# The down projection of a SwiGLU block by the 7-product 2x2 scheme

### What does this kernel compute?

```python
# x: [128, 32, 512], float32; 4096 tokens in all
x = x + ffn0(conv0(x))                   # 512-point convolution, base + mixture of 8 adapters
z = x @ W.T + b + (x @ A[id].T) @ B[id].T    # per-sample adapters, rank 16
gate_eff = gate_w * (gate_su @ gate_sv)  # [1792, 512], scales of rank 4
up_eff   = up_w   * (up_su @ up_sv)      # [1792, 512]
down_eff = down_w * (down_su @ down_sv)  # [512, 1792]
a = z @ gate_eff.T
b = z @ up_eff.T
x = x + (silu(a) * b) @ down_eff.T
```

### What does the change do?

Down too is computed by the seven products: the 14 chunks of the hidden values form seven pairs (two row blocks by two token halves), and each of the seven products j runs over the seven pairs p, one step i = 7 j + p with six matmuls. VectorE makes the sums of hidden blocks in place: t3 and t2 at the end of each pair, t1 in the first seven steps of down, t4 in steps 21 to 27. Sums of the products go through `u2d` and `u3d`, and partly into the residual tiles ahead of the last products. Down's weight blocks are combined and split once, during the pairs of group 0 (`split_down_pair`: per pair four 256-column sums and remainders of 512, 256 and 1024 columns on VectorE; the roundings are ScalarE's `plain_high` and `combined_high`, sent after the first two tiles of the pair), and stored split in DRAM; each group's down loads them from there into `wdn`, two products deep. The buffer `raw` is gone: gate and up tiles are loaded straight into the slots of `w_r` once these are free, and split there. Tiles 0 to 2 of a group are split in its unit stage, tiles 3 to 6 in its first pair.

```diff
-TILES = PAIRS * PRODS + 2 * CH
-ROUNDS = TILES // PRODS
+TILES = PAIRS * PRODS
+STEPS = PRODS * PAIRS
+PLAIN, COMBINED = (0, 4, 5), (1, 2, 3, 6)
+W_PARTS = ((0, 2), (2, 4), (4, 6), (6, 7))
+DN_PARTS = ((0, 4), (4, 7))
...
+XT_STEPS = (8, 9, 10, 11, 25, 26, 27, 29)
+AT_STEPS = (14, 19, 32, 38)
+BG_STEPS = (16, 33)
...
+        def hidden(g, row, half, p):
+            return act32[g % 2][:, HOME[row, half], p]
+        def hidden_source(g, i):
+            j, p = divmod(i, PAIRS)
+            return (hidden(g, 0, 0, p), hidden(g, 0, 0, p), t2s[:, p], hidden(g, 0, 1, p),
+                    hidden(g, 1, 0, p), t2s[:, p], hidden(g, 1, 1, p))[j]
...
+            def load_tiles(g, r, part):
+                j0, j1 = W_PARTS[part]
+                if r:
+                    wait_tile_used(sp, TILES * g + PRODS * (r - 1) + j1 - 1)
+                elif g:
+                    sp.wait_ge(dn_used, STEPS * (g - 1) + (STEPS - 3, STEPS, STEPS - 7, STEPS - 7)[part])
+                sp.dma_start(w_r[:, j0:j1, 1].bitcast(F32),
+                             ws_d[r, :, j0:j1].rearrange("p j m n -> p j (m n)")).then_inc(w_in[part], 16)
+            def load_down_tiles(g, j, part):
+                p0, p1 = DN_PARTS[part]
+                if j >= 2:
+                    sp.wait_ge(dn_used, STEPS * g + PAIRS * (j - 2) + p1)
+                else:
+                    wait_tile_used(sp, TILES * (g + 1) - PRODS + ((1, 3), (5, 6))[j][part])
+                sp.dma_start(wdn[:, j % 2, p0:p1].rearrange("p q s n -> p q (s n)").bitcast(F32), wdr_d[j, :, p0:p1]
+                             ).then_inc(wd_in[j % 2][part], 16)
...
                 for u in (2, 3):
                     hm_high(g, u)
                     bg_high(g, u)
-                if g == 0:
-                    for q in range(3):
-                        w_high(q)
+                for q in range(3):
+                    w_high(TILES * g + q)
                 z_copy(g, 1, 0)
                 z_high(g, 4)
                 z_copy(g, 1, 1)
                 z_high(g, 5)
-                if g == 0:
-                    for q in range(3, PRODS - 1):
-                        w_high(q)
                 z_copy(g, 1, 2)
                 z_copy(g, 1, 3)
                 for n in range(6, len(ZORD)):
                     z_high(g, n)
...
+            def act_high(g, i):
+                j, p = divmod(i, PAIRS)
+                if i < 3:
+                    wait(act, mul_done, 4 * PAIRS * (g + 1) - (0, 3, 2)[i] if i else 0)
+                    if g == 0 and i == 1:
+                        act.wait_ge(dw_out, 80 * PAIRS)
                 else:
-                    wait_tile_used(act, TILES * g + PAIRS * PRODS + a - 3)
...
+                    act.wait_ge(dn_used, STEPS * g + i - 2)
+                if j in (1, 2, 3, 5):
+                    act.wait_ge({1: t1_made, 2: t2_made, 3: t3_made, 5: t4_made}[j], PAIRS * g + p + 1)
+                else:
+                    act.wait_ge(mul_done, 4 * (PAIRS * g + p) + {0: 1, 4: 3, 6: 2}[j])
+                high(act_r[i % 3][:, 0], hidden_source(g, i)).then_inc(act_hi, 1)
...
             def pair(g, p):
                 n = PAIRS * g + p
                 q = TILES * g + PRODS * p
                 last = p == PAIRS - 1
+                if g == 0 and p:
+                    plain_high(p)
                 act.wait_ge(prod_done, 14 * n + 2)
                 act.wait_ge(z_split, 14 * (g + 1))
                 wait(act, mul_done, 4 * n - 1)
                 act.activation(s1[:], BA[:], ACT.Copy).then_inc(s1_made, 1)
+                w_high(q + 3)
+                w_high(q + 4)
+                if g == 0 and p:
+                    combined_high(p)
+                w_high(q + 5)
                 w_high(q + 6)
-                w_high(q + 7)
-                w_high(q + 8)
-                w_high(q + 9)
                 if last:
                     act_high(g, 0)
                 act.wait_ge(c22_made, n + 1)
...
                 act.wait_ge(prod_done, 14 * n + 9)
                 wait(act, mul_done, 4 * n - 3)
                 act.activation(g11[:], BA[:, 0], ACT.Silu).then_inc(silu_done, 1)
-                w_high(q + 10)
-                w_high(q + 11)
+                if not last:
+                    w_high(q + 7)
+                    w_high(q + 8)
+                if g == 0 and p == 0:
+                    plain_high(p)
+                    combined_high(p)
                 act.wait_ge(c21_made, n + 1)
                 act.activation(s1[:, 0], s1[:, 0], ACT.Silu).then_inc(silu_done, 1)
                 if last:
                     act_high(g, 1)
-                w_high(q + 12)
+                if not last:
+                    w_high(q + 9)
                 act.wait_ge(c12_made, n + 1)
                 act.activation(u2[:, 0], u2[:, 0], ACT.Silu).then_inc(silu_done, 1)
                 if last:
                     act_high(g, 2)
             def down(g):
...
+                for i in range(STEPS):
+                    if i + 3 < STEPS:
+                        act_high(g, i + 3)
+                    if i == PAIRS:
+                        act.wait_ge(dn_used, STEPS * g + PAIRS)
+                        act.activation(u2d[:], BA[:], ACT.Copy).then_inc(d1_copied, 1)
                     if g + 1 < NG:
...
+                        if i in XT_STEPS:
+                            xt_high(g + 1, *divmod(XT_STEPS.index(i), KD))
+                        if i in AT_STEPS:
+                            at_high(g + 1, AT_STEPS.index(i))
+                        if i in BG_STEPS:
+                            bg_high(g + 1, BG_STEPS.index(i))
...
             def w_low(q):
                 j = q % PRODS
                 dve.wait_ge(w_hi, q + 1)
-                low(w_r[:, j, 1], raw[:, j], w_r[:, j, 0]).then_inc(w_split, 1)
...
                 for u in (2, 3):
                     hm_low(g, u)
                     bg_low(g, u)
-                if g == 0:
-                    for q in range(3):
-                        w_low(q)
+                for q in range(3):
+                    w_low(TILES * g + q)
                 for k in range(2):
                     dve.wait_ge(z_made, 8 * g + 4 + k + 1)
                     dve.tensor_tensor(z32[:, 0, k], z32[:, 1, k], z32[:, 0, k], ALU.subtract).then_inc(zc_made, 1)
                     z_low(g, 4 + k)
-                if g == 0:
-                    for q in range(3, PRODS - 1):
-                        w_low(q)
                 for k in range(2):
...
+            def act_low(g, i):
+                dve.wait_ge(act_hi, STEPS * g + i + 1)
+                low(act_r[i % 3][:, 1], hidden_source(g, i), act_r[i % 3][:, 0]).then_inc(act_split, 1)
             def multiply(g, p, i, silu, gate, up):
                 row, half = MUL_ORDER[i]
                 dve.wait_ge(silu_done, 4 * (PAIRS * g + p) + silu)
-                dve.tensor_tensor(act32[g % 2][:, 2 * p + row, half * TOK:(half + 1) * TOK], gate, up, ALU.mult
-                                  ).then_inc(mul_done, 1)
+                dve.tensor_tensor(hidden(g, row, half, p), gate, up, ALU.mult).then_inc(mul_done, 1)
+            def hidden_sums(g, p):
+                n = PAIRS * g + p
+                dve.wait_ge(mul_done, 4 * n + 4)
+                dve.tensor_tensor(hidden(g, 0, 1, p), hidden(g, 1, 1, p), hidden(g, 0, 1, p), ALU.subtract
+                                  ).then_inc(t3_made, 1)
+                dve.wait_ge(t3_made, n + 1)
+                dve.tensor_tensor(t2s[:, p], hidden(g, 0, 1, p), hidden(g, 0, 0, p), ALU.add).then_inc(t2_made, 1)
+            def split_down_pair(p):
+                a11, a21 = dw_raw[:, 0, 0:2 * P], dw_raw[:, 0, 2 * P:DIM]
+                a12, a22 = dw_raw[:, 1, 0:2 * P], dw_raw[:, 1, 2 * P:DIM]
+                c1, c2, c3, c4 = (dw_comb[:, n, 1].bitcast(F32) for n in range(4))
+                dve.wait_ge(dw_in, 16 * (p + 1))
+                wait(dve, dw_out, 80 * p)
+                if p == 0:
+                    dve.wait_ge(z_full, 8)
+                dve.tensor_tensor(c1, a21, a22, ALU.add).then_inc(dw_step, 1)
+                dve.tensor_tensor(c3, a11, a21, ALU.subtract)
+                dve.wait_ge(dw_step, 2 * p + 1)
+                dve.tensor_tensor(c2, c1, a11, ALU.subtract).then_inc(dw_step, 1)
+                dve.wait_ge(dw_plain_hi, p + 1)
+                low(dw_row[:, :, 1], dw_raw[:, :, 0:2 * P], dw_row[:, :, 0]).then_inc(dw_split, 1)
+                dve.wait_ge(dw_step, 2 * p + 2)
+                dve.tensor_tensor(c4, a12, c2, ALU.subtract).then_inc(dw_made, 1)
+                low(dw_last[:, 1], a22, dw_last[:, 0]).then_inc(dw_split, 1)
+                dve.wait_ge(dw_hi, p + 1)
+                low(dw_comb[:, :, 1], dw_comb[:, :, 1].bitcast(F32), dw_comb[:, :, 0]).then_inc(dw_split, 1)
             def pair(g, p):
                 n = PAIRS * g + p
                 q = TILES * g + PRODS * p
                 last = p == PAIRS - 1
+                w_low(q + 3)
                 if p:
```

(173 more changed lines are left out.)

158 lines of the change are left out of this document (59 added, 99 removed).

### What did one profiled run look like?

How to read it: one execution, slowest core, us unless ns; L and a number is a source line. 1 busy time by engine, 2 the same in 40 slices (tenths; PEclk the granted TensorE clock), 3 DMA queues, 4 the chain that set the end, 5 groups by cost and what they waited for, 6 DMA issues and landing times.

```text
span 1269.1 us, 15715 instructions
## 1 busy us (share of the span) xinstructions
PE 1215.3 (96%) x5832; PEld 1021.3 (80%) x5832; DVE 827.4 (65%) x1310; ACT 500.0 (39%) x876; POOL 215.5 (17%) x221
## 2 busy tenths in 40 slices
PE   0889999999999999999999999999999999999998
PEld 0678888888788888888888888888888888888886
DVE  8676766764866767638676674677675637667653
ACT  1322222333633445445334553543345535334442
POOL 5044237101200003520000053200001610000000
PEclk9789999999999999999999999999999999999999
DMA  8667877863323245422322553033226521232432
GB/s 289 201 197 238 255 243 248 261 224 108 108 88 113 91 154 178 141 75 93 116 92 83 190 208 117 17 126 104 85 96 211 187 79 59 89 110 92 121 136 75
DMA packets 99342, 180.87 MB, mean 143 GB/s; under 512 B 9282, under 2 KB 59586, under 8 KB 93507
## 3 DMA queue, kind: packets, MB, share of 16 engines
q1 hardware_dynamic: 93890, 171.47, 41.3%
q0 software_dynamic: 5376, 8.40, 2.1%
HBM read 146.39 MB, written 33.46 MB: 142 GB/s over the span
## 4 chain that ended last, share of the span: by engine, by line
PE 87%; DVE 8%; DMA 3%; issue 1%; ACT 1%; SPq 0%; DVEq 0%; ACTq 0%
PE bank_a L1347 20%; PE bank_c L1347 20%; PE bank_d L1347 20%; PE bank_b L1347 14%; PE ps_base L1347 6%; PE ps_conv L1347 3%; DMA xa<-in_x_t 2%; PE ps_ag L1389 1%; DMA raw<-gate_up_scratch 1%; DVE ph_t L949 1%; DVE z_r L899 1%; PE ps_scale L1427 1%; DVE x1t L1059 0%; PE ps_ag L1391 0%; PE ps_scale L1347 0%
## 5 line engine op out<-in xcount | busy, mean ns | idle before, releaser
L899 DVE TENSOR_TENSOR w_r<-raw,w_r 128x512 fp32r<-128x512 f32 x308 | 207.6, 687 | 28.7 <-ACT w_r L656 28.7
L656 ACT ACTIVATE w_r<-raw 128x512 fp32r<-128x512 f32 x308 | 184.2, 621 | 79.9 <-PE bank_b L1347 50.4
L615 POOL DMA_INDIRECT low_raw<-in_lora_a,ia_u x96 | 100.6, 1048 | 602.0 <-DVE at_r L899 506.7
L1347 PE MATMUL bank_a<-z_r,w_r 128*128 128x512 f32 x672 | 161.6, 390 | 1.2 <-ACT s L848 1.2
L1347 PE MATMUL bank_d<-z_r,w_r 128*128 128x512 f32 x672 | 161.9, 390 | 0.6 <-DVE u L1305 0.5
L1347 PE MATMUL bank_c<-z_r,w_r 128*128 128x512 f32 x672 | 161.4, 389 | 0.0
L1347 PEld LDWEIGHTS bank_d<-z_r,w_r 128*128 128x128 f32 x672 | 125.9, 188 | 28.1 <-issue 2.1
L1347 PEld LDWEIGHTS bank_a<-z_r,w_r 128*128 128x128 f32 x672 | 125.9, 188 | 27.5 <-issue 1.6
L1347 PEld LDWEIGHTS bank_c<-z_r,w_r 128*128 128x128 f32 x672 | 126.2, 188 | 26.2
L899 DVE TENSOR_TENSOR act_r<-act,act_r 128x512 fp32r<-128x512 f32 x112 | 77.0, 691 | 87.9 <-ACT act_r L656 87.6
L656 ACT ACTIVATE act_r<-act 128x512 fp32r<-128x512 f32 x112 | 69.9, 628 | 107.3 <-PE bank_b L1347 66.4
(11 more groups left out here) (227 smaller groups left out, 1716.6 us busy)
## 6 DMA issues: line engine op xcount, KB each, us to landing
raw<-gate_up_scratch SPq DMA_DIRECT2D x28, 1024.0 KB, 5.2
raw<-gate_up_scratch SPq DMA_DIRECT2D x28, 768.0 KB, 4.4
toep<-kernel_scratch SPq DMA_DIRECT2D x32, 512.0 KB, 4.5
raw<-down_scratch SPq DMA_DIRECT2D x16, 1024.0 KB, 5.2
raw<-down_scratch SPq DMA_DIRECT2D x16, 768.0 KB, 4.7
xa<-in_x_t SPq DMA_DIRECT2D x8, 1024.0 KB, 9.6
x_scratch<-x1t SPq DMA_DIRECT2D x8, 1024.0 KB, 6.5
res<-x_scratch SPq DMA_DIRECT2D x8, 1024.0 KB, 6.5
```

The source lines that it names most:

```text
L615: pool.indirect_dma_start(dst, None, t["lora_a"], bass.IndirectOffsetOnAxis(ap=ia_u[:, sample:sample + 1], axis=0)).then_inc(a_in if g els ...
L656: return act.activation(out, in_, ACT.Copy)
L899: return dve.tensor_tensor(out, whole, high_.bitcast(F32), ALU.subtract)
L1347: last = pe.matmul(out, wk[a], xk[b], start=start and n == 0, stop=stop and n == total - 1, skip_group_check=more)
```

### What were the times without the change?

| | |
|---|---|
| time, median of 3 | 1268.92 us |
| profiled execution, its time / its span | 1270.88 us / 1269.1 us |
| mean granted TensorE clock | 0.992 |
| TensorE matmul busy | 1215.3 us (96%), 5832 instructions |
| VectorE busy | 827.4 us (65%) |
| ScalarE busy | 500.0 us (39%) |
| DMA | 180.87 MB, mean 143 GB/s |
| chain that ended last | PE 87%, DVE 8%, DMA 3% |

### What was predicted before the run?

TensorE was taken to bound the kernel: 1268.9 - 38.1 (matmuls saved) + 28 (late tiles) + 17 (VectorE in down) + 8 (hidden sums) + 2 (combining) = 1285.8 us. Predicted 1285 us, range 1266 to 1303.

### Did it help?

Run time went up by 7.6%.

The changed kernel takes 1365.51 us (median of four, 1362.34 to 1368.62) beside 1269.1 us for the kernel before in the same runs: ratio 1.0756, 95% interval 1.0728 to 1.0784. It is 96 us slower, with 168 matmuls fewer.

A forecast was written before the change was run, and what follows sets the result against it.

The forecast's parts named there:

- the cost of down: Down in each group: VectorE stalls of 17 us in all, and a late third split of 8 us in all.
- 168 matmuls at 0.227 us: Down on TensorE: 294 matmuls a group instead of 336, taking 38.1 us off the path.
- Weight tiles 3 and 4: Each group's first pair: products 3 and 4 start 3.7 and 3.3 us late, 28 us in all.
- VectorE's surplus of work in down: Down, steps 21 to 28 and 32 to 33: VectorE has more work than TensorE, 17 us of stall in all.
- The last pair's hidden sums: Start of down: they precede its third split, wanted at 2.7 us and ready at 4.7; 8 us in all.
- Combining down's weights in the first group: Pairs of group 0: 3.5 us more VectorE work in each, nearly all in its slack; costs 2 us.
- 1 us of extra VectorE work at steps 32 and 33: Down, steps 32 and 33: VectorE gets another 1 us more than TensorE takes, part of the 17 us stall.
- The strongest way to the other side: Down's VectorE surplus absorbed, last pair's sums free, only late tiles 3 and 4 remain: about 1259 us; faster given 0.12.

### Why was the prediction wrong?

The prediction was 1285 us, slower, with a range up to 1303; measured were 1365.5 us beside 1269.1 before. The direction was right, the size was out of the range. The step that failed is the cost of down: besides 8 us at its start, the prediction had it lose only what VectorE has too much to do, 17 us. It had no term for the gathers that bring the next group's adapter tiles, whose chain of 14.3 us had 13.6 us before and has 6.8 us after the change. They made TensorE wait 44.8 us, and 52 us of the 96 went when only the places of these tiles were moved. The second failure is that waits were priced at their own length, without the slow clock behind them. Step by step:

- **The kernel is bound by TensorE, and 168 matmuls at 0.227 us are 38.1 us saved.** Held. In the kernel with both repairs (adapter splits and weight tiles moved) waits of 29.5 us and 12.4 us of extra busy time less 38.1 us give +3.8 us, and the spans differ by 4.0 us.
- **Weight tiles 3 and 4 come late in each group's first pair, 7 us a group, 28 in all.** The waits were there as forecast: 3.47 and 3.17 us in the first group, some 26.5 us in all. The price was not: behind them the clock was at its half level (granted 0.50), so twelve matmuls took 5.28 us instead of 2.72. Splitting tiles 3, 4 and 5 of each group in the stage ahead (the unit stage) brought 34.3 us (1365.5 to 1331.2), though it also left new waits of up to 3.1 us.
- **VectorE's surplus of work in down costs 5 us a group, 2 in the last, 17 in all.** Held, once the gathers were out of the way: with both repairs down lasts 73.5 us in the third group for 66.6 us of matmuls, 4.4 us of it at steps that waited for VectorE's splits, and 71.4 us in the last group, 2.3 of it so. In the changed kernel itself the short waits for VectorE in down come to 4.8 us only (7.9 with both repairs).
- **The last pair's hidden sums cost 2 us a group at the start of down.** TensorE waited 2.36 us at the third step in three groups; in the first it waited 2.5 us for the stored weights instead. Making the sums later cut the wait to 0.91 us, but no change of the whole time is shown: the kernel was 2.6 us faster where the gathers had more room and 3.0 us slower where they had not, and both differences lie within the spread of the executions.
- **Combining down's weights in the first group costs 2 us, being in VectorE's slack.** Mis-sized. With both repairs the first group's products take 145.2 us (322.3 to 467.5) where a later group's take 134.7: 10.5 us, and 2.5 us more pass before the stored weights arrive. The sum looked at the amount of work (3.5 us more for VectorE in a pair of 19 us, which the trace bears out) and not at the order: the split stands ahead of the product sums that TensorE waits for, and it waits 0.8 us for ScalarE in its middle. Waits of 3.1, 2.1, 1.2 and 1.0 us in that stage are its trace.
- **Missing altogether: the gathers of the next group's adapters.** This is the main cause. The forecast did not name them; at most they were in its 1 us of extra VectorE work at steps 32 and 33. That each tile waits for a chain was not looked at, though the trace of the kernel before showed it: ScalarE waited nine times for these gathers, 35.6 us in all, and TensorE not once, for two of its steps covered the waits inside down (up to 3.8 us). Two steps were 5.4 us then and are 2.7 us now. The change counts their places in steps and halves the step, from 2.72 to 1.36 us. Before, the first two A tiles stood 5 steps apart, 13.6 us; after, 5 steps again, 6.8 us. The chain between them (split, free buffer, eight gathers issued in 10.5 us, landing) takes 14.3 us from 1038.90 to 1053.22. TensorE waited six times, 6.8 to 8.0 us, 44.8 us in all. With nothing but the steps of these splits moved, the A tiles 13 steps apart, the kernel took 1313.4 us instead of 1365.5, and 1.035 times the kernel before instead of 1.0756: 52 us, of 96.
The account of the profiled execution, in us:

| | |
|---|---|
| matmuls saved | -38.1 |
| six waits behind the gathers | +44.8 |
| waits for weight tiles 3 and 4, four groups | +26.5 |
| third step of down, three groups | +7.1 |
| first group: combining and first load of down's weights | +7.3 |
| short waits for VectorE in down | +4.8 |
| low clock, and the drain at each break | +42.3 |
| rest | +0.5 |
| sum; the spans differ by | 95.2 |

The strongest way to the other side that was named (1259 us, if only the late tiles remain) did not come either: with both causes repaired the kernel is still 0.48% slower than the one before (1276.5 us, interval 1.0034 to 1.0063). The 38 us saved and the 4 us lost on top then go to the combining in the first group (13), VectorE's surplus in down (15), the start of down (7.5), the copy of s (4.6 of waits, 1.2 of them there before) and what is left of low clock (3.3, in part within the others).

What stays open: why the first gather took 3.56 us in one profiled execution where 1.1 to 1.3 us is usual, whether making the last pair's sums later gains or loses anything, and why one wait of 3.5 us is followed by the half clock and another is not.

### What carries over to other kernels?

When a loop's step gets shorter, everything placed by counting steps moves closer together in time. List each transfer that is started by one such operation and awaited by a later one, and compare its whole chain (release, issue, landing) with the new distance; here 14.3 us met 6.8. An in-order engine passes such a wait on to work that has nothing to do with it, and the profile names the innocent neighbour (VectorE's split, or no one): follow the wait through one engine more. Look in the kernel before for engines that already wait without holding up the bottleneck: here ScalarE's 35.6 us were the warning. And price a wait of the matrix engine with the clock that it loses behind it: here 90.5 us of waits brought some 36 us more.

### What did the runs show of the hardware?

- Eight indirect gathers of 128 rows of 256 bytes took GpSimd 10.5 us to issue: 0.94 to 1.3 us each with 0.30 us between. ScalarE started on the tile 2.9 us after the issue of the last of them ended, at 1050.3. The Trainium skill, page "DMA: Bandwidth & Descriptors", section "Anatomy of one DMA — SWDGE (gpsimd) path", has a fit of 2.0 us plus the bytes by 436 GB/s for one such DMA. An estimate by it for these 32 KB is 2.1 us; the median here was 3.6 us from issue to landing (24 gathers in down of the third group), so the measurement decides. The issue of eight in a row, not the landing of one, is the larger part of the chain.
- At the half clock a 512-column matmul took 0.44 us from start to start (5.28 us for twelve), at the full clock 0.227 us. A wait of 3.47 us left the twelve matmuls behind it nearly at full length (3.06 us shown, 2.88 without a wait); a second one of 3.17 us, 3 us of work later, was followed by the half clock. In the last group one wait of 3.45 us was enough (5.49 us for twelve), in the third a first wait of 3.46 us was not (3.02 us).
- One GpSimd gather took 3.56 us and two, in a different kernel, 5.36 and 5.37 us, where the median is 0.95 to 1.04 us.
